# Query bounds as four rows of the stacked operand, squares on column halves, and first attention outputs ahead of second keys, in a fused vision-and-text block

**Profile.** The page is one execution under the profiler, slowest core; times in us unless marked ns, Lnnn a source line. Parts: engine busy times, 40 slices in busy tenths (PEclk is TensorE's granted clock), DMA queues, the critical chain, the costliest instruction groups (busy, mean ns, idle before and its releaser), DMA issues.

```text
span 83.3 us, 1984 instructions; the slowest of 8 cores (81.7 to 83.3 us)
## 1 busy us (share of the span) xinstructions
PE 74.8 (90%) x790; PEld 67.2 (81%) x790; DVE 46.6 (56%) x127; ACT 36.8 (44%) x92; POOL 24.9 (30%) x60
## 2 busy tenths in 40 slices
PE   2999925998999999999989999979999999999960
PEld 2999915887788676778877998859999979999950
DVE  4860486072884789297699945684832945100040
ACT  0500060329597346796388237176293133534000
POOL 5988089507795008404000600030000040000000
PEclk9999999999999999999999999999999999999999
DMA  0989999940027556766420000000000000200003
GB/s 6 253 205 276 320 289 300 250 161 11 12 52 174 129 119 140 164 143 151 102 55 0 8 0 0 0 0 8 0 0 0 0 0 8 94 0 0 0 2 110
DMA packets 3291, 7.38 MB, mean 89 GB/s; under 512 B 929, under 2 KB 1362, under 8 KB 3282
## 3 DMA queue, kind: packets, MB, share of 16 engines
q1 hardware_dynamic: 3136, 7.22, 32.5%
q10 hardware_dynamic: 146, 0.03, 0.2%
HBM read 3.92 MB, written 0.43 MB: 52 GB/s over the span
## 4 chain that ended last, share of the span: by engine, by line
PE 65%; DMA 12%; DVE 8%; ACT 7%; SPq 3%; issue 2%; DVEq 0%
DMA second<-x_second 12%; PE banks L1031 11%; PE banks L1016 9%; PE banks L959 7%; PE banks L887 6%; DVE bounds L634 4%; PE banks L856 4%; PE banks L946 4%; PE banks L895 4%; PE banks L980 4%; PE banks L815 3%; ACT context L468 2%; PE banks L832 2%; PE banks L929 2%; PE banks L916 2%
## 5 line engine op out<-in xcount | busy, mean ns | idle before, releaser
L634 DVE TENSOR_REDUCE bounds<-banks 91x12 f32<-91x768 f32 (+1 forms) x12 | 10.9, 949 | 3.3 <-PE banks L887 3.2
L325 POOL TENSOR_TENSOR rstd<-var_eps,pow_tile 128x1 f32<-128x1 f32 (+2 forms) x6 | 4.0, 678 | 23.4 <-DVE var_eps L586 23.4
L688 DVE TENSOR_TENSOR h<-banks,h 128x384 f32<-128x384 f32 (+2 forms) x7 | 2.9, 439 | 11.2 <-PE banks L1031 8.9
L1016 PE MATMUL banks<-qk_hi,up_hi 128*128 128x256 f32 (+1 forms) x36 | 8.9, 319 | 0.0
L812 PE MATMUL banks<-qk_lo 128*128 128x256 f32 x28 | 6.1, 377 | 1.5 <-DVE qk_lo L711 1.5
L461 ACT ACTIVATE qp<-banks 128x272 f32<-128x272 f32 x12 | 4.1, 399 | 7.1 <-PE banks L930 7.1
L959 PEld LDWEIGHTS banks<-context,qp 128*68 128x68 f32 x96 | 6.3, 142 | 0.9 <-issue 0.8
L959 PE MATMUL banks<-context,qp 128*68 128x34 f32 x96 | 6.3, 227 | 0.5 <-ACT context L468 0.5
L812 PEld LDWEIGHTS banks<-qk_lo 128*128 128x128 f32 x28 | 5.2, 268 | 1.5 <-DVE qk_lo L711 1.5
L1031 PE MATMUL banks<-w_sb,front 128*128 128x192 f32 x36 | 6.3, 326 | 0.0
L887 PE MATMUL banks<-proj,qk 32*91 32x128 f32 (+1 forms) x144 | 5.4, 279 | 0.7 <-ACT qk L433 0.3
(11 more groups left out here) (115 smaller groups left out, 168.4 us busy)
## 6 DMA issues: line engine op xcount, KB each, us to landing
stack<-qk_hi SPq DMA_DIRECT2D x16, 102.0 KB, 2.2
front<-front_x SPq DMA_DIRECT2D x3, 368.0 KB, 5.2
stack<-qk_lo SPq DMA_DIRECT2D x8, 102.0 KB, 2.2
up_raw<-w_t SPq DMA_DIRECT2D x1, 768.0 KB, 13.2
w_sb<-w SPq DMA_DIRECT2D x1, 576.0 KB, 10.8
w_raw<-w_qk SPq DMA_DIRECT2D x1, 384.0 KB, 8.3
second<-x_second SPq DMA_DIRECT2D x1, 384.0 KB, 10.2
w_raw<-w_vo SPq DMA_DIRECT2D x1, 384.0 KB, 11.1
```

What stands on the lines that cost most here:

```text
L325: nc.gpsimd.tensor_tensor(rstd[n][:, at], var_eps[n][:, at], pow_tile[:, at], ALU.pow).then_inc(rstd_ready, 1)
L634: nc.vector.tensor_reduce(bounds[g][0:rows, t, s * QUAD:s * QUAD + HEADS].rearrange("p (a h) -> p a h", a=2), banks[0:rows, 2 * s:2 * s + ...
L1016: last = nc.tensor.matmul(banks[:, UP_BANKS[g][c % ahead], 0:FFN_TOKENS[g]], wt, x, start=(n == 0), stop=(n == 4))
```

**Old kernel.**

- median of 3 runs: 84.32 us (84.11 to 84.36)
- profiled execution: its own time: 85.06 us
- span of its slowest core (5): 83.3 us; cores 81.7 to 83.3
- granted TensorE clock: 1.0 on seven cores, 0.997 on one
- TensorE busy (matmul): 74.8 us, 90% of the span, 790 instructions
- VectorE busy: 46.6 us, 56%
- ScalarE busy: 36.8 us, 44%
- GpSimd busy: 24.9 us, 30%
- chain of waits by engine: PE 65%, DMA 12%, DVE 8%, ACT 7%
- stack transfers, high parts: 16, 2.2 us from issue to landing

**Computes.**

```python
h = concatenate([patches(x) @ W + b, txt], axis=1)            # 68 tokens of 192
q, k, v = split_heads(layernorm(h) @ (Wq, Wk, Wv))            # 12 heads of 16
def features(z, is_query):                                    # 64 features
    dash = einsum('bhsd,md->bhsm', 16 ** -0.25 * z, proj)
    diag = 0.5 * 16 ** -0.5 * sum(z * z, -1)
    stab = max(dash, -1) if is_query else max(dash, (-2, -1)) # over tokens too for keys
    return 64 ** -0.5 * (exp(dash - diag - stab) + 1e-4)
qp, kp = features(q, True), features(k, False)
out = (qp @ (kp.T @ v)) / (qp @ sum(kp, tokens))
h = h + out @ Wo
h = h + gelu(layernorm(h) @ W1 + b1) @ W2
```

**Modification.** Five parts. The query's bound goes into the stack: four further rows (two of the high part and two of the low part of `nb`, for the two heads of a pair) against four rows of -1 in `proj_st`, so that one product does what two did; the stack's product has 100 rows in place of 96. Four small transfers a group bring the rows. The squares' products (`diag_of`) of both groups run in one loop, group 0 to partitions 0 to 63 and group 1 to partitions 64 to 127 of one bank. The attention outputs of group 0 stand ahead of the keys' features of group 1. Queries use three banks in place of two. The order on ScalarE and VectorE follows, and three filler products (`keep_clock`) are taken out.

```diff
 VW = DH + 1
+STACK_ROWS = 3 * QUAD + 4
+
...
         w2_sb = sb("w2_sb", [P, HC, DIM])
-        proj_st = sb("proj_st", [3 * QUAD, P], F32R)
-        sel_q, sel_k = sb("sel_q", [P, HEADS * FEAT], F32R), sb("sel_k", [P, HEADS * FEAT], F32R)
+        proj_st = sb("proj_st", [STACK_ROWS, P], F32R)
+        sel_k = sb("sel_k", [P, HEADS * FEAT], F32R)
...
         qk_sq = [sb(f"qk_sq{g}", [P, CHUNKS, GT]) for g in range(GROUPS)]
-        stack = [sb(f"stack{g}", [3 * QUAD, CHUNK_PAIRS, CHUNKS, GT], F32R) for g in range(GROUPS)]
+        stack = [sb(f"stack{g}", [STACK_ROWS, CHUNK_PAIRS, CHUNKS, GT], F32R) for g in range(GROUPS)]
...
             return tiles + [(LEFT_ROWS, slice(0, LEFT_ROWS))] if g == 1 else tiles
+        def query_bank(g, p):
+            return banks[:, (FOUR[g][3], FOUR[g][0], FOUR[g][1])[p % QUERY_BANKS], 0:GT]
+
...
                 place(qk_lo, 1, queries, stacked_q)
+                for n, (first, ready) in enumerate(((0, nb_hi), (2 * QUAD, nb_ready))):
+                    sp.wait_ge(ready[g], 1)
+                    for r in range(2):
+                        row = 3 * QUAD + 2 * n + r
+                        sp.dma_start(stack[g][row:row + 1, 0:2].bitcast(F32).rearrange("p a c t -> p (a c t)"),
+                                     nb[g][first + r:first + HEADS:2].bitcast(F32)).then_inc(stacked_q[g], 16)
...
             sp.wait_ge(sel_made, 1)
-            sp.wait_ge(sel_cleared, 2)
             for n in range(2):
-                for sel, row in ((sel_q, 2 * n), (sel_k, 2 * n + 1)):
-                    sp.dma_start(sel[row * QUAD:(row + 1) * QUAD].bitcast(F32), sel_raw[:]).then_inc(sel_ready, 16)
+                rows = slice(3 * QUAD + 2 * n, 3 * QUAD + 2 * n + 2)
+                sp.dma_start(proj_st[rows].bitcast(F32), sel_raw[0:2, 0:P]).then_inc(sel_ready, 16)
+            sp.wait_ge(sel_cleared, 1)
+            for row in (1, 3):
+                sp.dma_start(sel_k[row * QUAD:(row + 1) * QUAD].bitcast(F32), sel_raw[:]).then_inc(sel_ready, 16)
...
                 act.wait_ge(diag_mm[g], 1)
-                nc.scalar.activation(diag[g][:], banks[0:2 * QUAD, DIAG_BANK, 0:GT], ACT.Copy).then_inc(diag_ready[g], 1)
+                nc.scalar.activation(diag[g][:], banks[g * 2 * QUAD:(g + 1) * 2 * QUAD, DIAG_BANK, 0:GT], ACT.Copy).then_inc(diag_ready[g], 1)
...
                 act.wait_ge(fq_mm[g], p + 1)
-                nc.scalar.activation(qp[g][:, p], banks[:, FOUR[g][p % 2], 0:GT], ACT.Exp).then_inc(qp_exp[g], 1)
+                nc.scalar.activation(qp[g][:, p], query_bank(g, p), ACT.Exp).then_inc(qp_exp[g], 1)
...
             square_qk(1)
+            act.wait_ge(up_raw_in, 16)
+            split_ffn(0)
             copy_diag(0)
+            copy_diag(1)
...
             copy_values(1, 1)
-            copy_diag(1)
...
             exp_k(0, 1)
-            act.wait_ge(up_raw_in, 16)
-            split_ffn(0)
+            split_ffn(1)
             exp_k(0, 2)
-            split_ffn(1)
...
             copy_context(0)
-            exp_k(1, 0)
-            exp_k(1, 1)
-            exp_k(1, 2)
-            exp_q(1, 0)
-            exp_q(1, 1)
+            for t in range(len(KEY_TILES)):
+                exp_k(1, t)
             output_hi(0)
-            exp_q(1, 2)
-            exp_q(1, 3)
-            exp_q(1, 4)
-            exp_q(1, 5)
+            for p in range(PAIRS):
+                exp_q(1, p)
...
                 nc.vector.memset(lo[REST:P].bitcast(F32), 0.0).then_inc(cleared, 1)
-            for sel in (sel_q, sel_k):
-                nc.vector.memset(sel[:].bitcast(F32), 0.0).then_inc(sel_cleared, 1)
+            nc.vector.memset(sel_k[:].bitcast(F32), 0.0).then_inc(sel_cleared, 1)
...
             eps_k(0, 0)
+            eps_k(0, 1)
...
             maxima(1, 1, 1)
-            eps_k(0, 1)
+            eps_q(0, 0)
+            eps_q(0, 1)
...
             maxima(1, 2, 1)
+            for p in range(2, PAIRS):
+                eps_q(0, p)
             bound_of(1)
-            for p in range(PAIRS):
-                eps_q(0, p)
-            for n in range(2):
-                for half in range(2):
-                    split_ffn_lo(n, half)
+            divide(0, 0)
+            divide(0, 1)
+            split_ffn_lo(0, 0)
+            split_ffn_lo(0, 1)
...
             eps_k(1, 1)
-            divide(0, 0)
-            divide(0, 1)
+            split_ffn_lo(1, 0)
+            split_ffn_lo(1, 1)
+            eps_q(1, 0)
             output_lo(0)
-            for p in range(3):
+            for p in range(1, PAIRS):
...
             attention_residual(0)
-            for p in range(3, PAIRS):
-                eps_q(1, p)
...
                 pe.wait_ge(qk_sq_ready[g], 1)
-                last = nc.tensor.matmul(banks[0:2 * QUAD, DIAG_BANK, 0:GT], diag_w[:, c], qk_sq[g][:, c],
+                last = nc.tensor.matmul(banks[g * 2 * QUAD:(g + 1) * 2 * QUAD, DIAG_BANK, 0:GT], diag_w[:, c], qk_sq[g][:, c],
...
                         j, c = pair_at(PAIRS + 3 * a + n)
-                        nc.tensor.matmul(bank[:, n * P:(n + 1) * P], stack[g][:, j, c, tokens], proj_st[:],
+                        nc.tensor.matmul(bank[:, n * P:(n + 1) * P], stack[g][0:3 * QUAD, j, c, tokens], proj_st[0:3 * QUAD],
...
             def features_q(g, p):
-                bank = banks[:, FOUR[g][p % 2], 0:GT]
                 j, c = pair_at(p)
-                nc.tensor.matmul(bank, proj_st[:], stack[g][:, j, c], start=True, stop=False)
-                nc.tensor.matmul(bank, sel_q[:, p * P:(p + 1) * P], nb[g][:], start=False, stop=True
-                                 ).then_inc(fq_mm[g], 1)
+                nc.tensor.matmul(query_bank(g, p), proj_st[:], stack[g][:, j, c], start=True, stop=True).then_inc(fq_mm[g], 1)
...
             dash(0, 2)
+            pe.wait_ge(qk_ready[1], 2)
+            values(1, 0)
...
             for c in range(CHUNKS):
-                diag_of(0, c)
-            pe.wait_ge(qk_ready[1], 2)
-            values(1, 0)
+                for g in range(GROUPS):
+                    diag_of(g, c)
...
             dash(1, 0)
-            pe.wait_ge(diag_ready[0], 1)
-            for c in range(CHUNKS):
-                diag_of(1, c)
...
                 if p == 0:
-                    pe.wait_ge(stacked_q[g], 16 * 6)
-                if p < 2:
-                    pe.wait_ge(kp_exp[g], 3)
+                    pe.wait_ge(stacked_q[g], 16 * 10)
+                if p < QUERY_BANKS:
+                    pe.wait_ge(kp_exp[g], 2 if p == 0 else 3)
                 else:
-                    pe.wait_ge(qp_exp[g], p - 1)
+                    pe.wait_ge(qp_exp[g], p - QUERY_BANKS + 1)
...
             context_of(0, 0)
-            dash(1, 2)
...
             queries(0, 1)
-            context_of(0, 1)
+            dash(1, 2)
...
             queries(0, 3)
-            transpose_bounds(1)
-            context_of(0, 2)
+            context_of(0, 1)
...
             queries(0, 5)
-            features_k(1, 0)
-            features_k(1, 1)
-            pe.wait_ge(kp_exp[1], 1)
-            features_k(1, 2)
-
+            context_of(0, 2)
+            transpose_bounds(1)
...
             attend(0, 1)
+            features_k(1, 0)
+            features_k(1, 1)
+            transpose_o(0)
+            pe.wait_ge(kp_exp[1], 1)
+            features_k(1, 2)
             queries(1, 0)
+            context_of(1, 0)
             queries(1, 1)
-            context_of(1, 0)
-            transpose_o(0)
...
             context_of(1, 1)
-            project_o(0)
...
             queries(1, 5)
+            project_o(0)
             context_of(1, 2)
-            keep_clock(3, 6)
...
 BETWEEN_PARTS = 4
+
+QUERY_BANKS = 3
```

**Effect.** The changed kernel took 98.78 us (median of 4 runs, 95.77 to 106.36) against 84.34 us before (84.11 to 84.50). The ratio is 1.142, with a 95% interval of 1.131 to 1.152: 14% slower. Two of its four runs, 106.36 us and the profiled one of 100.82 us (core 5 at 99.1 us), have one or two cores further behind than the rest and are left out of the ratio, as such runs are for every kernel here; the other two took 95.77 and 96.73 us, and the loss that is explained is the one that all eight cores show.

A forecast was written before the change was run, and what follows sets the result against it. No single engine was taken to bound the kernel: TensorE, VectorE and ScalarE hand over between 26 and 57 us. Last context copies 1.1 us sooner and an unchanged tail gave 84.3 - 1.1 = 83.2 us, range 82.2 to 84.6.

The forecast's parts named there:

- the gap without filler: Stretch of some 1.1 us where the removed filler stood, ahead of group 1's attention outputs; expected to leave the clock alone.
- The 18% for slower: Chance given to a slower kernel, with late row transfers as the strongest way there; faster had 0.70, same 0.12.
- side by side: Both column halves of the squares' products run at once: TensorE loses 3.1 us of work; otherwise 0.5 us lost.
- forecast 3.7 us sooner: Group 0's attention outputs start when its context copies end, near 41.7 us in place of 45.44.
- forecast 1.1 us sooner: Second half, group 1: last context copies at 53.9 us in place of 54.97, a gain of about 1.1 us.
- nothing up to the third keys' scores: No saving counted before the third keys' scores at 38.2 us; second maxima of group 1 start where they did.
- one more correction: Second key correction of group 0, 0.55 us, put ahead of group 1's second maxima; exponentials perhaps 0.45 us sooner offset it.
- second queries at 48.2: After outputs end near 44.8, second keys (3 x 1.06 us) and a transpose (0.4); start hardly before 48.34.
- The rival named for slower: Eight more row transfers at 1 us each land at 51.5, second queries stall 3 us: about 85.3 us; slower 0.18.
- the 0.6 of the sum: Issue time in us per added row transfer; eight, with 2.2 us to landing, give 48.3, just in time.
- the 1.0 of the rival: Issue time of 1 us per added row transfer, with which the rows land at 51.5 us.

**Why the prediction was wrong.**

The change was forecast at 83.2 us, 1.1 us faster than before, and it took 98.78 us (median of 95.77, 96.73, 100.82 and 106.36 us). The main cause is the clock of TensorE. The new order leaves the engine without work for 1.16 us ahead of the first keys' features and for 0.89 us ahead of the first attention outputs, 9 us later; between 40.5 and 44.5 us the granted clock then fell from 2.4 to 1.2 GHz on seven cores (on the eighth at 32.5 us) and stayed there for 27 to 31 us (45 on the eighth). With products of no use in four idle stretches, and the change otherwise whole, the kernel took 84.03 us: some 12 us less than its two shortest runs, 95.77 and 96.73 us, and 0.7% less than before the change.

**The failed step.** The prediction said of the gap without filler, some 1.1 us, that it would "leave the clock alone". That sentence looked only at the gap ahead of the second outputs, where the filler was removed, and took its length for harmless with no row behind it. Even that gap was not: with only the stretch ahead of the first outputs filled, three cores came to it at full clock, stood idle for 1.25 us, and all three fell to half the clock at 55.2 to 55.8 us. The forecast itself had moved the outputs of group 0 up to wait for their context copies, and taken 1.6 us of squares out from between two waits. Both are new idle stretches, and I priced them as free time because the chain of waits did not grow. The kernel before never showed such a stretch in this part: the longest between 26 and 62 us was 0.53 to 0.55 us on all cores, and there a filler ran right ahead of it. Against this, a forecast needed either a row for a gap of about 1 us in this part of the kernel with the clock held, or a chance for the fall. The 18% for slower had another mechanism behind it, and the range ended at 84.6.

**Which part of the change did it.** In the kernel before, with the attention outputs of group 0 moved ahead of the second keys and nothing else changed, TensorE sat idle for 2.15 us and the clock fell on all cores: 100.7 us, 19% slower than before. In the changed kernel a filler in that stretch alone moved the fall from 41-44 us to 50-56 us in the profiled run; a filler in the stretch opened by the merged squares alone left it where it was (95.9 us), and so did the removed filler put back alone (100.5 us). With three stretches filled (all but one of 0.56 us ahead of the queries' features of group 1), two cores of eight still fell near 50 us in the profiled run, just behind the open one, and 22 of 40 cores over five runs. What the merged squares would do by themselves was not tried. But a core whose clock fell near 32 us, about a microsecond behind the stretch that they open, was seen in two profiled runs with that stretch open, and a clock under 0.78 in four of seven such runs and in none of the 13 with a filler there. How the two stretches share in the fall at 41-44 us stays open: on one core (2) it came at 40.65 us, when the second had lasted 0.3 us, and yet filling the second alone kept all eight cores up through it.

**The schedule by itself: right in kind, half a microsecond short.** The squares of both groups ran side by side, as the prediction assumed: 1.67 us for both, 1.59 us for one before. The outputs of group 0 were forecast 3.7 us sooner (41.7 for 45.44 us), and with four stretches filled, so at full clock, they started 2.97 us sooner on core 1. The outputs of group 1 were forecast 1.1 us sooner, and were 0.64 us sooner. About half of what is missing at the first and most of it at the second arose early. The prediction counted nothing up to the third keys' scores, as the exponentials of group 0's keys would end 0.45 us sooner and so make room for one more correction ahead of the second maxima of group 1. On core 1, with four stretches filled, they ended 0.03 us sooner (34.41 for 34.44): the keys' features started at 31.68 us as before although 1.6 us of squares ahead of them were gone, because they then waited for ScalarE's copies of the values. With the extra correction the second maxima started 0.42 us later and the third scores 0.40. The sum also had the second queries at 48.2, where its own terms (44.8, 3 x 1.06 and 0.4) make 48.4; on core 1 they started 0.11 us later than before, not sooner. The kernel at full clock gained 0.37 us by its medians (84.03 for 84.40), 0.7% by the ratio, which fits the 0.64 us of the core better than the forecast's 1.1.

**The rival named for slower was not it.** It was the row transfers, landing too late for the second queries, at 85.3 us; its own stall of 3 us on 83.2 would make 86.2. Four issues took 2.9 us, 0.7 us each, between the 0.6 of the sum and the 1.0 of the rival. With three stretches filled the last of them was issued by 44.9 us and the second queries started at 47.17 us on core 0, right behind the keys' features, with no idle time in between; the stall of 3 us was not there.

**Reading the loss.** TensorE's busy time rose from 74.8 to 89.5 us with 15 products fewer, and the products' mean rose (227 to 305 ns for the attention outputs) while ScalarE's stayed (399 ns). A busy time that grows while work shrinks is a clock, and the clock line of the page has it at 5 tenths over 17 of 40 slices.

**What to carry to other kernels.**

Ahead of a reordering, list the stretches in which TensorE will have nothing to do, also those that lengthen no wait on the chain, and ask what the clock does behind each; here stretches of 1.16 and 0.89 us in a part that had none of over 0.3 us cost some 12 us, against 0.4 us that the reordering gained with the clock held. Work that is taken out between two waits, or moved from behind a wait to ahead of it, also leaves its place empty: put independent products there first, and filler where there are none. Judge such a change with the clock held, so that the schedule and the clock are seen apart.

**What the runs showed of the hardware.**

- Idle stretches of about 1 us, in a part where TensorE was otherwise busy, were followed by half the clock; in one execution of the changed kernel the fall came on seven cores from 0.6 us ahead of the start of the first outputs to some 3 us behind it. The same kernel kept or lost the clock by core: with three stretches filled, 18 of 40 cores over five runs stayed at 2.4 GHz and 22 fell. The Trainium skill, "TensorE: Matmul & The Clock Gate", "Loop structure matters more than you think", has an idle wait of 8 us as its case in which the clock drops to half; this case's rows show it after waits of 1.16 and 0.89 us, so a much shorter wait is no safe one.
- Once fallen at 41 to 44 us, the clock stayed low for 27 to 31 us although TensorE was busy for nearly all of that time (on core 1 2.00 of 2.00 us in each of the windows from 42 to 58 us), and came back between 70.5 and 74 us, in the feed-forward part. A core that fell at 50 us came back at 67 us, and one that fell at 55.2 us at 62.5 us, also in the feed-forward part.
- A small transfer of one row of the stack's parts (1 x 6 x 272 values) kept SyncE 0.7 us to issue, no less than one of 32 rows (0.6 us).
